# Conv-attention hybrid on 8 cores: running sums as adding DMAs, more subtractions on GpSimd, key part in column tiles, a new order

## The diff under test

- The running sum D is no longer a GpSimd instruction. GpSimd issues a DMA from the exponentials to the sum, the first as a copy and the others with an add in the DMA. Each waits for the one before it.
- 75 of the 128 subtractions are on GpSimd (48 before) and 53 on VectorE (80 before); 68 of the 128 copies are on ScalarE (80 before).
- `ADDED` goes from (4, 1, 2, 2, 3, 4) to (1, 0, 2, 2, 4, 4).
- The key part L5 writes four column tiles of 32 output rows, two matmuls for each, in place of eight matmuls of 128 output rows.
- The scheduler has ranks for each kind in each query group or segment of 8 blocks, adds `SWITCH` to the rank of a TensorE instruction in another tile mode than the last one, and no longer counts DMA-issuing instructions as users of the port that VectorE and GpSimd share.
- T2 has a buffer of its own. Code for subtractions and probability sums by DMA is there too; the tables choose it for no turn.

```diff
-ADDED = (4, 1, 2, 2, 3, 4)
+ADDED = (1, 0, 2, 2, 4, 4)
...
-RANK = {"TR": 0.57, "C": 2.35, "QK": 0, "PV": 3.81, "T": 2.7, "Z": 0.51, "EX": 3.09, "D": 1.93, "Ev": 1.65, "CP": 0, "SUB": 6.32, "Eq": 2.44, "L": 3.74, "F1": 1.95}
-
-LEAD = (-8.3, 21.9, 4.7, 22.0, 14.9, 17.5, 31.0, 3.5)
-HOLD = (2.5, -36.8, -16.4, -11.3, -29.1, 0.3)
+SEGMENT = 8
+SWITCH = 45.41
...
-    TILED = {"TR": 1, "C": 1, "PV": 1, "F3": 1, "FB": 1, "X2": 1, "QK": 2}
+    TILED = {"TR": 1, "C": 1, "PV": 1, "F3": 1, "FB": 1, "X2": 1, "L5": 1, "QK": 2}
...
-                    options.append((max(t, now), self.stages[me][2], order[me], t, me))
+                    place = self.stages[me][2]
+                    if e == "PE" and self.tiled(me[1:]) != tiling:
+                        place += SWITCH
+                    options.append((max(t, now), place, order[me], t, me))
...
-        put("POOL", "D", (n,), 0.05 + 1.25 * w, behind, RANK["D"] + HOLD[x.w])
+        behind = done[:1] + done[2:] + [("DMA", "D", n - 1) if n else None, ("PE", "FA", x.end - 1 - PER) if x.opens and x.end > PER else None]
+        put("POOL", "D", (n,), 0.95, behind, pri("D", segment(n)))
+        put("DMA", "D", (n,), 1.35 * w, [("POOL", "D", n)], 0, 2.2)
...
-                    pool.tensor_copy(dst, src).then_inc(s_ds, 1)
+                    pool.wait_ge(s_ds, 16 * n)
+                    pool.dma_start(dst, src).then_inc(s_ds, 16)
                 else:
-                    pool.wait_ge(s_ds, n)
-                    pool.tensor_tensor(dst, dst, src, ALU.add).then_inc(s_ds, 1)
+                    pool.wait_ge(s_ds, 16 * n)
+                    pool.dma_start(dst, src, accum_op=ALU.add).then_inc(s_ds, 16)
...
-                for r in range(KEYS):
-                    last = mm(y[:, 0:CHUNK // KEYS], w1b[:, r, :], XC[:, r:CHUNK:KEYS], start=(r == 0), stop=(r == KEYS - 1))
+                for half in range(2):
+                    for j in range(4):
+                        r, h = 2 * j + half, slice(32 * j, 32 * j + 32)
+                        last = mm(y[h, 0:CHUNK // KEYS], w1b[:, r, h], XC[:, r:CHUNK:KEYS], start=(half == 0), stop=(half == 1),
+                                  skip_group_check=True)
```

More of the change, by code:

```diff
@@ L127, in conv_before, with subtracted_by, summed_by_dma, dma_sums_before @@
     return max((i for i in range(max(0, P - 2), P) if conv_bank(i) == conv_bank(P)), default=None)
-def sub_on_vector(P):
-    return P % UPQ in SUB_V[P // (2 * UPQ)]
 def copy_on_scalar(P):
-    return P % UPQ in CP_A[P // (2 * UPQ)]
-SUB_V = ((1, 3, 4, 5, 6), (4, 5), (1, 3, 4, 7), (0, 1, 2, 3, 5, 7), (1, 2, 3, 5, 6), (0, 1, 2, 3, 5, 6, 7), (1, 2, 3, 4, 5, 7), (0, 2, 4, 5, 6))
-CP_A = ((0, 1, 3, 4, 5, 6, 7), (1, 2, 3, 4, 6, 7), (0, 1, 7), (0, 2, 4, 5, 6, 7), (3,), (0, 2, 4, 6, 7), (0, 2, 4, 7), (0, 1, 2, 3, 4, 5, 7))
+    return COPIED_BY[P // UPQ][P % UPQ] == "A"
+def subtracted_by(P):
+    return SUBTRACTED_BY[P // UPQ][P % UPQ]
+def summed_by_dma(P):
+    return SUMMED_BY[P // UPQ][P % UPQ] == "D"
+def dma_sums_before(P):
+    return sum(1 for i in range(P) if summed_by_dma(i))
+def pri(kind, i):
+    return RANK[kind][i]
+def segment(n):
+    return n // SEGMENT
+SEGMENT = 8
+SWITCH = 45.41
+COPIED_BY = ('AAVAAVAA', 'VAAVAAVV', 'VAAVAAVA', 'AVVVAAAA', 'VVVAVAAV', 'VAAAVAAV', 'AVVAAVVV', 'AVVVVAVV', 'VAAVAAVV', 'AAVAAVVA', 'VVAAVVVV', 'VAVVVAAA', 'AVVVAAVA', 'AVAAAVVA', 'AAVAVAAA', 'VAAVAAVA')
+SUBTRACTED_BY = ('GGVGGGGG', 'GVVGGVVG', 'GGGGGGVG', 'GGVVGVGV', 'GGGVVVGG', 'GGVGVVGV', 'GVVVGGGG', 'GVGGVGGV', 'GVVVGVGG', 'VVVVGGVV', 'VGVVGGVG', 'GGGGVGGV', 'GVVGGGVV', 'VGVGVVGV', 'GVGVGVVG', 'GGGGGGGV')
+SUMMED_BY = ('PPPPPPPP', 'PPPPPPPP', 'PPPPPPPP', 'PPPPPPPP', 'PPPPPPPP', 'PPPPPPPP', 'PPPPPPPP', 'PPPPPPPP', 'PPPPPPPP', 'PPPPPPPP', 'PPPPPPPP', 'PPPPPPPP', 'PPPPPPPP', 'PPPPPPPP', 'PPPPPPPP', 'PPPPPPPP')
 PE_PACE = 1.05
 EARLY_PACE = 1.2
-LATE = {"PE": 0.2, "DVE": 0.08, "ACT": 0.1, "POOL": 0.05, "SP": 0.0}
+LATE = {"PE": 0.2, "DVE": 0.08, "ACT": 0.1, "POOL": 0.05, "SP": 0.0, "DMA": 0.0}
 SPAN = {("PE", "QK"): 1.064, ("PE", "PV"): 2.16, ("DVE", "MX"): 1.131, ("ACT", "EX"): 0.947, ("DVE", "X0"): 1.06,
@@ L177, in __init__ @@
         self.stages, self.ring = {}, {}
-        self.taken = {e: [] for e in ("PE", "ACT", "DVE", "POOL", "SP")}
+        self.taken = {e: [] for e in ("PE", "ACT", "DVE", "POOL", "SP", "DMA")}
         self.n, self.at = {}, {}
@@ L196, in shares, with by_dma @@
             return me[1] in ("Z", "SUB", "K", "X0", "Ea", "Ev", "Eq", "FAd")
-        return me[0] == "POOL"
+        return me[0] == "POOL" and me[1] in ("SUB", "L1", "g1", "G3") and not self.by_dma(me)
+    def by_dma(self, me):
+        return me[1] == "SUB" and subtracted_by(me[2]) == "D"
     def tiled(self, key):
@@ L260, in lay_out @@
                     span += self.DRAIN
-            if e == "POOL":
+            if e == "POOL" and self.shares(me):
                 port[e] = at + span
@@ L296, in count_events @@
                 self.mark("cv", key[1])
+            elif key[0] == "SUB":
+                self.mark("sv", key[1])
             if key[0] in self.FILL:
@@ L306, in count_events @@
         for key in self.taken["POOL"]:
-            if key[0] == "SUB":
+            if key[0] == "SUB" and subtracted_by(key[1]) == "G":
                 self.mark("sg", key[1])
@@ L354, in plan @@
                     behind += [("DVE", "MX", TURNS - 1), copied(TURNS - 1)]
-            prior_tr = put("PE", "TR", (R,), 0.02 + 0.858 * w, behind, RANK["TR"] + HOLD[x.w])
+            prior_tr = put("PE", "TR", (R,), 0.02 + 0.858 * w, behind, pri("TR", segment(n)))
         behind = [("PE", "TR", 4 * n + 3), prior_e]
         if x.before is not None:
-            behind += [("PE", "C", x.before), None if blocks[x.before].kept else ("POOL", "D", x.before)]
-        prior_e = put("ACT", "E", (n,), 0.05 + 0.427 * w, behind, 1)
+            behind += [("PE", "C", x.before), None if blocks[x.before].kept else ("DMA", "D", x.before)]
+        prior_e = put("ACT", "E", (n,), 0.05 + 0.427 * w, behind, pri("E", segment(n)))
         done = [prior_e, ("PE", "C", n - 1) if n else None]
@@ L381, in plan @@
         if c < KEPT:
-            put("PE", "FA", (c,), 0.3, [("POOL", "D", n), ("DVE", "FAd", c - 1) if c else None], 3, ring=[7])
+            put("PE", "FA", (c,), 0.3, [("DMA", "D", n), ("DVE", "FAd", c - 1) if c else None], 3, ring=[7])
         put("DVE", "FA", (c,), 0.9, [("PE", "FA", c)] if c < KEPT else [("PE", "C", n), ("DVE", "FAd", c - 1)], 2)
@@ L435, in prep @@
             put("DVE", "G4", (i,), 0.7, [("POOL", "G3"), ("DVE", "G4", i - 1) if i else None], 3.5 if i else 3)
-        for kind, pe_span, span, rank in (("Ea", 1.05, 0.85, 0.9), ("Ev", 1.1, 2.0, RANK["Ev"])):
+        for kind, pe_span, span, rank in (("Ea", 1.05, 0.85, 0.9), ("Ev", 1.1, 2.0, pri("Ev", 0))):
             for ch in range(NCH):
@@ L468, in conv @@
                     behind += [("PE", "PV", P - NRING)]
-                put(eng, "CP", (P,), 0.904 if eng == "ACT" else 1.133, behind, RANK["CP"] + LEAD[c])
+                    if summed_by_dma(P - NRING):
+                        behind += [("DMA", "S", P - NRING)]
+                put(eng, "CP", (P,), 0.904 if eng == "ACT" else 1.133, behind, pri("CP", q))
                 behind = [("PE", "QK", P), ("DVE", "MX", P - 1) if P else None, copied(P) if p == 0 or copy_on_scalar(P) else None,
                           copied(P - 1) if p == 1 else None]
[L472 to L475, removed]
+                put("DVE", "MX", (P,), 1.15 if p else 0.01, behind, pri("MX", q))
+                how = subtracted_by(P)
+                old = max((i for i in range(P) if subtracted_by(i) == how), default=None)
+                behind = [("DVE", "X2", q), copied(P), sub(old) if old is not None and how != "D" else None]
+                put(sub(P)[0], "SUB", (P,), {"V": 1.18, "G": 2.6, "D": 1.35}[how], behind, pri("SUB", q))
+                if how == "D":
+                    put("DMA", "SUB", (P,), 3.6, [("POOL", "SUB", P)], 0, 1.0)
+                put("ACT", "EX", (P,), 1.0, [("DMA", "SUB", P) if subtracted_by(P) == "D" else sub(P), ("ACT", "EX", P - 1) if P else None], pri("EX", q))
                 behind = [("ACT", "EX", P), ("PE", "PV", P - 1) if P else None]
@@ L480, in conv @@
                     behind.append(("DVE", "F1", q - 1))
-                put("PE", "PV", (P,), 2.16, behind, RANK["PV"] + LEAD[c])
+                dma = [i for i in range(q * UPQ, P + 1) if summed_by_dma(i)]
+                if summed_by_dma(P):
+                    first = dma[0] == P
+                    last = ("PE", "PV", q * UPQ - 1) if q else None
+                    put("POOL", "S", (P,), 0.95, [("ACT", "EX", P), last if first else ("DMA", "S", dma[-2])], pri("S", q))
+                    put("DMA", "S", (P,), 2.7, [("POOL", "S", P)], 0, 2.0)
+                span = 1.73 if summed_by_dma(P) else 2.16
+                if p == UPQ - 1 and dma:
+                    behind.append(("DMA", "S", dma[-1]))
```

(53 more changed lines are left out.)

47 lines of the change are left out of this document (24 added, 23 removed), and 2 rows, old and new, of the table SPAN.

## What the kernel has to compute

```python
# layer 0, x is (4, 128, 64, 64); e1, e2 have 64 channels, asm 128
v = _gn(x)
e1, e2, asm = (prelu(conv1x1(v, w, b), a) for w, b, a in ((w1, b1, a1), (w2, b2, a2), (wa, ba, aa)))
score = softmax(einsum('nci,ncj->nij', e1, e2), axis=2)       # 4096 x 4096
x = x + einsum('nij,ncj->nci', score, asm)
# layer 1, additive attention over 4096 tokens, A = 16
t = _to_tokens(x); u = _ln_t(t)
f = u @ W1[:128]; g = u @ W1[128:]
s = tanh(f[:, :, None, :] + g[:, None, :, :] + b1) @ w2 + b2
e = exp(s) * strictly_lower
t = t + (e / (e.sum(-1) + 1e-10)) @ u
# then the expert FFN
t = t + ffn(_ln_t(t))
```

## Where the time went without the edit

| | |
|---|---|
| time, median of 3 runs | 1590.31 us (1587.67 to 1594.18) |
| span of the profiled execution, core 0, the slowest | 1605.1 us |
| spans of the 8 cores | 1566.6 to 1605.1 us |
| TensorE matmuls busy | 1355.3 us, 84% |
| VectorE busy | 1267.5 us, 79% |
| ScalarE busy | 1279.8 us, 80% |
| GpSimd busy | 259.7 us, 16% |
| GpSimd running sum (L928), 59 of one group | 1705 ns mean |
| GpSimd subtraction (L938), 128x1024 | 2604 ns mean |
| VectorE subtraction (L1440), 128x1024 | 1422 ns mean |
| ScalarE copy of scores (L997), 128x1024 | 1018 ns mean |
| chain that ended last, ScalarE's share / issue | 18% / 5% of the span |

### Its profile

The page is one execution under the profiler, slowest core; times in us unless marked ns, Lnnn a source line. Parts: engine busy times, 40 slices in busy tenths (PEclk is TensorE's granted clock), DMA queues, the critical chain, the costliest instruction groups (busy, mean ns, idle before and its releaser), DMA issues. The chain is left out here.

```text
span 1605.1 us, 33899 instructions; the slowest of 8 cores (1566.6 to 1605.1 us)
## 1 busy us (share of the span) xinstructions
PE 1355.3 (84%) x14688; PEld 568.7 (35%) x14688; DVE 1267.5 (79%) x2074; ACT 1279.8 (80%) x1025; POOL 259.7 (16%) x139
## 2 busy tenths in 40 slices
PE   4688989999999999999999998766877777777877
PEld 2344445344334433333333332222322222222344
DVE  6986976489998886988898888878877777767851
ACT  3353633999999999888988889999999999999800
POOL 1113332022222211121231312220000000000000
PEclk9998878899999998788998778997999999999988
DMA  3000000000000000000000060001000000000185
GB/s 97 1 2 21 2 8 21 17 6 9 1 22 9 21 2 2 15 14 2 2 15 1 2 197 13 1 21 46 1 1 1 1 1 27 1 1 1 43 301 149
DMA packets 10564, 44.05 MB, mean 27 GB/s; under 512 B 1200, under 2 KB 1200, under 8 KB 6960
## 3 DMA queue, kind: packets, MB, share of 16 engines
q1 hardware_dynamic: 10256, 41.36, 8.1%
q10 hardware_dynamic: 160, 0.52, 0.1%
HBM read 36.64 MB, written 5.24 MB: 26 GB/s over the span
## 5 line engine op out<-in xcount | busy, mean ns | idle before, releaser
L1374 DVE TENSOR_SCALAR nh_slots_and_score_slots<-_query_part_then_e_twice,key_part 128x1024 f32<-128x1024 f32 (+17 forms) x1072 | 665.8, 677 | 158.5 <-PE ps L1065 158.0
L974 ACT ACTIVATE nh_slots_and_score_slots<-nh_slots_and_score_slots 128x4096 f32<-128x4096 f32 (+15 forms) x268 | 707.9, 2709 | 36.2 <-DVE nh_slots_and_score_slots L1374 36.0
L1065 PE MATMUL ps<-nh_slots_and_score_slots,packed 128*32 128x512 f32 (+3 forms) x4352 | 528.4, 592 | 126.3 <-ACT nh_slots_and_score_slots L974 110.9
L1065 PEld LDWEIGHTS ps<-nh_slots_and_score_slots,packed 128*32 128x32 f32 x4352 | 119.4, 113 | 411.0 <-ACT nh_slots_and_score_slots L974 212.9
L980 ACT ACTIVATE nh_slots_and_score_slots<-_query_part_then_e_twice,key_part 128x512 f32<-128x512 f32 (+19 forms) x400 | 261.3, 709 | 2.5 <-PE ps L1065 2.5
L1047 PE MATMUL ps<-nh_slots_and_score_slots,asm_tokens 128*32 128x256 f32 x2816 | 187.1, 411 | 10.0 <-ACT nh_slots_and_score_slots L1005 10.0
L928 POOL TENSOR_TENSOR context_and_exp_sums<-context_and_exp_sums,exp_scores 128x512 f32<-128x512 f32 (+7 forms) x59 | 100.6, 1705 | 521.8 <-ACT exp_scores L991 372.3
L1111 PE MATMUL ps<-_query_part_then_e_twice,e_even_and_odd_blocks 64*64 64x256 f32 x2048 | 150.8, 413 | 24.1 <-DVE conv_small_buffers L1408 18.6
L1047 PE MATMUL ps<-exp_scores,normed_tokens 128*32 128x512 f32 (+3 forms) x1152 | 140.3, 591 | 17.3 <-DVE exp_scores L1350 15.6
L1005 ACT ACTIVATE nh_slots_and_score_slots<-nh_slots_and_score_slots 128x1024 f32<-128x1024 f32 x88 | 92.0, 1051 | 70.0 <-DVE nh_slots_and_score_slots L1440 38.4
L1047 PEld LDWEIGHTS ps<-nh_slots_and_score_slots,asm_tokens 128*32 128x32 f32 x2816 | 93.1, 117 | 106.8 <-issue 37.3
(11 more groups left out here) (179 smaller groups left out, 1179.4 us busy)
## 6 DMA issues: line engine op xcount, KB each, us to landing
nh_slots_and_score_slots<-in_up_w SPq DMA_DIRECT2D x7, 1024.0 KB, 9.6
y_scratch<-residual_chunks SPq DMA_DIRECT2D x16, 256.0 KB, 2.0
residual_chunks<-y_scratch SPq DMA_DIRECT2D x15, 256.0 KB, 2.9
_query_part_then_e_twice<-in_up_w SPq DMA_DIRECT2D x3, 1024.0 KB, 14.1
_query_part_then_e_twice<-in_x SPq DMA_DIRECT2D x4, 512.0 KB, 7.9
residual_chunks<-in_x SPq DMA_DIRECT2D x8, 256.0 KB, 3.5
more_score_slots<-in_up_w SPq DMA_DIRECT2D x2, 1024.0 KB, 8.1
conv_small_buffers<-in_up_w SPq DMA_DIRECT2D x2, 1024.0 KB, 8.3
```

The lines of the kernel that those rows point to most:

```text
L974: nc.scalar.activation(z, z, ACT.Tanh).then_inc(s_th, 1)
L1065: last = mm(PS[32 * k:32 * k + 32, blk.bank + h, lo - CHUNK * h:hi - CHUNK * h], w2k[:, g, :], tanh_slots(R)[:, k, lo:hi], start=(g == 0), ...
L1374: last = v.tensor_scalar(tanh_slots(R)[:, k, q:blk.width], query_part(CHUNK * blk.c + q, CHUNK * blk.c + blk.width), KB[:, kg:kg + 1], Non ...
```

## A guess before measuring

TensorE was taken as the bound up to about 950 us, ScalarE from then on. Gains of 10, 9 and 15 us (minus 34), against 8 us more on VectorE, left minus 26: about 1564 us, between 1532 and 1602.

## Timing with the edit

Slower: a run takes 2.8% more time than it did.

The changed kernel is slower: 1637.3 us median (1633.3 to 1644.0, 4 runs) against 1591.2 us, a ratio of 1.0277, 95% interval 1.0246 to 1.0309. On a second chip, where all experiments but one ran, both kernels are faster and the ratio is smaller: 1602 us against 1581 us, 1.0132 (1.0093 to 1.0171). The ratios, and the times in whole microseconds, are of undisturbed runs alone (1635 us against 1591 us on the first chip); the medians over all runs, given to a tenth, can differ a little.

The account below looks back on a forecast made before the run.

Parts of the forecast that it names:

- TensorE's idle time: Up to 950 us, about 55 us idle; fewer mode switches, ScalarE copies and VectorE subtractions should fill some 15 us.
- the port: GpSimd, mostly idle, loses about 160 us of additions, gains 70 us of subtractions; VectorE's additions meet it less often.
- VectorE's relief: 27 subtractions of 1.4 us fewer on VectorE, among what fills TensorE's idle time up to 950 us.
- ScalarE in window 4: 24 groups leave the biased form, saving 22 us of ScalarE; 10 us counted, for blocks after the conv part.
- The column tiles: They shorten L5, 18.4 us in all, by perhaps half: 9 us gained while TensorE is the bound.
- The adding DMAs: Running sums off the path: the wait has nearly two blocks of slack, so a DMA of a few us costs nothing.
- The strongest rival named: Slow sums delay ScalarE's exponentials in 96 blocks, 0.5 us each: about 1621 us; slower by over 0.5% had chance 0.14.
- The last window: It can't open before the conv part is through, so no order mixes them; its work stays as it was.

## Looking back

### Why the prediction was wrong

The prediction gave 1564 us, 26 us less than the kernel before; measured were 46 us more by the medians, 44 us by 1635 against 1591 us. On a second chip the change cost 21 us.

**The main cause.** Two parts, of which the first is shown. (1) The change gives GpSimd 75 of the subtractions where it had 48, seven of them in the last query group. There GpSimd issued one of the new adding DMAs and then ran six subtractions without a gap. They kept one addition of VectorE waiting, so that it took 14.80 us where it takes 0.74 us, and left ScalarE idle for 11.69 us, late in the part that must end before the last window opens. On the second chip the change cost 1.3%. With the same subtractions spaced out it cost 0.5 to 0.7%, with the old division of them and new orders 0.7%. So 10 to 13 us, half of that 1.3% or somewhat more, is this. It takes both halves of the change: with the running sums as GpSimd additions again, eight GpSimd instructions followed one another at the same place, VectorE got one addition in for each of them, at 2.9 us, and none was held longer. That kernel was still slower (2.9% over the kernel before), with GpSimd at work some 110 us more beside VectorE.

(2) On the first chip a further 23 us came with TensorE's granted clock: 0.80 to 0.81 on the eight cores from 400 to 700 us in the profiled run, against 0.93 to 0.99 for the kernel before. The kernel before had its low stretches elsewhere there (0.82 to 0.89 from 200 to 400 us on six cores, 0.84 to 0.87 from 700 to 950 us on all). The same changed kernel on the second chip had 0.94 to 0.95 from 400 to 700 us, and reached its last key part at 967 us, not 996. That the clock goes with these 23 us is measured; why the changed kernel is granted less on that chip was not found. The remaining 0.5 to 0.7% is open too.

**The step that failed first: TensorE's idle time.** The prediction let 15 us of TensorE's idle time up to 950 us be filled, by fewer mode switches, fewer copies on ScalarE and fewer subtractions on VectorE; it put that idle time at 55 us, of which the rows of 400 to 950 us show 33. It grew instead. On the second chip, from 400 to 950 us, TensorE was idle 78 us with the whole change and 43 us in the kernel before with adding DMAs alone, and ScalarE waited 60 us for VectorE's additions, against 15. The last key part came 33 us later. On the first chip TensorE was busy 206 us from 700 to 950 us where it had been 237. The clock was taken for granted: it was 0.84 to 0.94 in the rows used, and 0.81 for 300 us was in no term of the sum and in no rival.

**The step behind it: the port.** The prediction said that GpSimd is mostly idle, and that the change makes VectorE's additions meet it less often. It weighed busy sums: the running sums leave, subtractions come. The sums were wrong in size: only 64 blocks have a running sum on GpSimd, not 96, for the last window sums on TensorE; about 105 us leave, not 160, and about 80 us of subtractions come, not 70. GpSimd's busy time went up, from 259.7 to 297.9 us, but some 60 us of it are the issues of DMAs; its arithmetic fell from 260 to about 240 us. So the direction was right by the sum, and the loss came all the same: what a shared port costs goes by how GpSimd's instructions follow one another while VectorE waits, which a sum doesn't show. The Trainium skill, "SBUF — State Buffer", section "SBUF: two separate sides", calls the shared port pair an exclusive lock: the side that starts first has it for its whole instruction, and the other fully blocks. With the sums on GpSimd the trace agrees, one addition of 2.9 us for each instruction of GpSimd. Behind a DMA issue it differs: VectorE stayed blocked over six of GpSimd's instructions.

**VectorE's relief.** It counted 27 subtractions of 1.4 us less. 27 left, but the other 53 grew: 1666 and 1858 ns mean for the two buffers, against 1422 and 1374 ns before. Groups by form, after:

```profile
L1530 DVE TENSOR_TENSOR nh_slots_and_score_slots<-nh_slots_and_score_slots,conv_small_buffers 128x1024 f32<-128x1024 f32 x35 | 58.1, 1666 | 0.2
...
L1530 DVE TENSOR_TENSOR more_score_slots<-more_score_slots,conv_small_buffers 128x1024 f32<-128x1024 f32 x18 | 33.4, 1858 | 0.1
```

The adding DMAs alone, in the kernel before, took VectorE's busy time from 1267.5 to 1224.1 us; with the whole change it was 1284.0 us. The relief was real, brought no time by itself (0.9977), and the rest of the change used it up.

**ScalarE in window 4.** It counted 10 us of gain, for the blocks behind the conv part, from 24 groups in one instruction each. Behind the last key part the kernel did become shorter, by 6 us (636 to 630 us, means of the cores on the first chip), and with these groups put back into the form in which ScalarE adds the key part, the order kept, that stretch took 634 us against 629 us. Ahead of it VectorE became the busiest engine. Undone, the whole ratio was 1.0048 on a third chip against 1.0066 on the second, within the intervals: no gain of the whole is measured.

**The column tiles.** The prediction took half of the 18.4 us off; the key part's matmuls now take 5.3 us, 13 us less, more than said. The tiles were not run alone, and whether any of it reached the end of the kernel isn't shown.

```profile
L1287 PE MATMUL ps<-normed_channels,packed 128*32 128x64 f32 x128 | 5.3, 294 | 0.0
```

**The adding DMAs.** Their landing is off the path, as forecast: alone in the kernel before they measured 0.9977 (0.9946 to 1.0008). The strongest rival named, sums so slow that the exponentials wait for them, was thus the wrong one. What was in no rival is that GpSimd's issue of such a DMA, ahead of a row of subtractions, keeps VectorE out over the row.

**The last window.** No order mixed it with the conv part, as forecast, and the time was set by when it opened.

### What to carry to other kernels

- Where two engines share a port, look at how the helper's instructions follow one another, not at busy sums: list the places where it has several ready at once (here all that wait for one reduced maximum), above all behind a DMA that it issues, and space them out or divide them. Six in a row behind a DMA issue cost 10 to 13 us, which the same six with gaps of 1.3 us and more did not.
- Taking work off a nearly idle engine gives room only if nothing worse is put there. Compare the change's parts singly: the DMAs alone cost nothing, and their use together with the new subtractions did.
- A mean over a kernel that TensorE bounds holds for one granted clock. Look at the clock of each stretch in both profiles before a cause is named, and run both kernels on the same chip.

### What the runs showed of the hardware that was not expected

- One VectorE addition of 128x1024 can be held for 14.80 us by six consecutive subtractions of GpSimd (14.02 us for six, 2.34 us each) behind a DMA that GpSimd issued; with gaps of 1.3 us and more between them none is held over 2.9 us. With a GpSimd addition in place of the DMA issue, VectorE got in at 2.9 us each under eight instructions in a row. While held it counts as busy.
- The same program had a ratio of 1.0277 on one chip and 1.0132 on another. On the first the granted clock was 0.80 to 0.81 on all eight cores for 300 us, while TensorE was busy 92% of the time; on the second it was 0.94 to 0.95 in the same stretch, with TensorE busy 88%. On the first chip, too, cores differed: in one of the changed kernel's four runs cores 2 and 3 had a mean clock of 0.96 and took 1588 and 1578 us, the other six 0.89 to 0.91 and 1623 to 1636 us.
